# Cross-attention and a product-key expert layer: the one-hot products of the pick expansion stream 96 columns instead of 64

## The chip, the cores and the metric

The kernel runs on one core of a Trainium2 chip. The metric is the device time of one execution in microseconds, as the median of several runs. TensorE (PE, with its weight loads as PEld), VectorE (DVE), ScalarE (ACT) and GpSimd (POOL) run their own instruction streams and meet at semaphores; SyncE (SP) issues the DMAs.

## The reference

For each of 16 batches of 256 tokens, with width 256:

```python
x = x + attention(layernorm(x), ctx, w_q, w_k, w_v)        # one head, causal, f32
xn = rmsnorm(layernorm(x)) * norm_w
q = (xn @ w_q.T).reshape(b, t, 8, 2, 128)
sim1, sim2 = q[..., 0, :] @ keys[:, :, 0].T, q[..., 1, :] @ keys[:, :, 1].T   # 64 keys each
s1, i1 = top_k(sim1, 8); s2, i2 = top_k(sim2, 8)
fs, pk = top_k(s1[..., :, None] + s2[..., None, :], 8)     # 8 picks of each of 8 heads
fi = index of the picked expert, i1 * 64 + i2              # 4096 experts
hidden = gelu(xn . expert_down[fi]) * relu(fs)
x = x + sum over heads and picks of hidden * expert_up[fi]
```

## The kernel before, in words

The kernel gathers no expert. It computes all 4096 experts densely and multiplies each by a weight that is zero where the token has not picked it. So for every batch it needs S, the weight of every expert for every token: 128 partitions (half of the expert's code) by 32 expert tiles by 256 tokens, kept in `s_all`.

**The pick expansion** makes S on TensorE, and it is the part that the change touches. The 64 picks of a token, for two tokens (t = 0 and 1, one from each half of the batch), lie along the 128 partitions. `hot_a` is a one-hot of the low code of each pick (128 columns for a token pair), and `hot_b` is the pick's weight times a one-hot of the expert tile j (32 columns for t = 0, 32 for t = 1, and each as a high and a low f16 part). For one token pair, the product of `hot_a` (the weights loaded into the array) with `hot_b` (the moving operand, 64 columns, L1017) is S for that pair. The two parts are accumulated, so a pair takes two products, each with its own weight load. 16 pairs form a group, there are 8 groups a batch and 16 batches: 16 x 8 x 16 x 2 = 4096 products.

Eight pairs share one PSUM bank of 512 f32 columns (`s_ps`, two banks a group). Before the change the bank is laid out as (t, j, n), with n the pair. One product therefore writes 64 columns that lie 8 f32 (32 bytes) apart. ScalarE then reads the bank from end to end and stores it to `s_all` (L471).

**The order of the work** is written by hand. Every engine's program walks iterations `it` = 0 to 18, each with 16 slots k. In an iteration, different batches are at different stages: the attention and key scores of batch `it` (front), the picks and the expansion of batch `it - 1` (pick), and the dense expert layer of batch `it - 2` (dense), with a tail three batches behind. On TensorE a slot holds, in this order: 12 products with `expert_down` (L985, 256 columns each), a correction (L991, 512 columns), 12 products with `expert_up` (L967, L969), then in slots 7 to 14 one group of the expansion (L1017, 32 products), then the front's products (L1096 in slots 8 to 11). In slots 0 to 6 the `expert_up` products come after the front's.

On VectorE, `one_hot` builds the group's operands (L779, L783, L788), and it waits until the products of the group two before have ended, since `hot_a` and `hot_b` have two buffers each. TensorE waits for `hot_ready` (the operands) and for `s_stored` (ScalarE has emptied the banks of the group before). VectorE also does the searches for the top 8 (L686, L688, L704, L712) and the multiplication by S (L802). ScalarE does the gelu (L436) and the splits of the hidden values (L419, L426).

GpSimd builds the constants at the start (L363 to L379); `consts` is raised by the last of these, and TensorE and VectorE begin only after it.

Of the kernel before, what the change touches and what calls it, by code (L numbers as in the profile page):

```python
# [6 lines left out]
def cross_attention_and_expert_ffn(  # L7
# [27 lines left out]
    F32, F16 = mybir.dt.float32, mybir.dt.float16  # L35
    U16, I32 = mybir.dt.uint16, mybir.dt.int32
    ALU = mybir.AluOpType
    ACT = mybir.ActivationFunctionType
    X = mybir.AxisListType.X

    P = 128
    NBATCH, NTOK, D = x.shape
    NT = NTOK // P
# [5 lines left out]
    NE = NEXP // P  # L49
# [3 lines left out]
    GT = 16  # L53
    HG = GT // 2
    NG = P // GT
    SLOTS = NPAIR
    TURN_AT = 5
    S_AT = (7, 8, 9, 10, 11, 12, 13, 14)
# [22 lines left out]
    with es:  # L81

        def sb(name, shape, dt=F32):
            return es.enter_context(nc.sbuf_tensor(name, shape, dt))
# [50 lines left out]
        token_scale = sb("token_scale", [P, 3, NT])  # L135
        hot_a = sb("hot_a", [P, 2, GT, P], F16)

        hot_b = sb("hot_b", [P, 2, GT, 2, NT * NE], F16)
        hot_j = sb("hot_j", [P, GT, NE], F16)

        work = hot_a[:, 0].rearrange("p c t -> p (c t)")
# [35 lines left out]
        s_ps = bank[4:6]  # L177
# [182 lines left out]
        @block.gpsimd  # L360
        def _(pool):
            st = Steps(pool, setup_pool)
            st.add(nc.gpsimd.memset(ident[:], 0.0))  # L363
            st.add(nc.gpsimd.memset(ident16[:], 0.0))
            st.add(nc.gpsimd.memset(minus16[:], 0.0))
            st.add(nc.gpsimd.memset(causal[:], 0.0))
            st.add(nc.gpsimd.memset(weights_t[:].rearrange("p c q t e -> p (c q t e)"), 0.0))
            st.add(nc.gpsimd.iota(col[:], [[1, P]], base=0, channel_multiplier=0,
                                  allow_small_or_imprecise_dtypes=True))
            st.met()  # L370
            for m, one in ((ident, 1.0), (ident16, 1.0), (minus16, -1.0)):
                st.add(nc.gpsimd.affine_select(out=m[:], in_=m[:], compare_op=ALU.not_equal, fill=one, base=0,
                                               pattern=[[-1, P]], channel_multiplier=1))
            for c in (0, 2 * P):
                st.add(nc.gpsimd.affine_select(out=causal[:, c : c + P], in_=causal[:, c : c + P],
                                               compare_op=ALU.is_ge, fill=NEG, base=0,
                                               pattern=[[-1, P]], channel_multiplier=1))
            st.met()
            nc.gpsimd.memset(newton[:], 0.0).then_inc(consts, 1)  # L379
            rmax = bass.bass_isa.ReduceOp.max  # L380
            pool.wait_ge(down_loaded, 16 * 3)
            for i in range(NCHUNK):
                if i == NCHUNK - 1:
                    pool.wait_ge(key_max_ready, 1)
                    nc.gpsimd.partition_all_reduce(key_scale, key_max, P, rmax).then_inc(key_max_shared, 1)
                tiles = slice(i * NE // NCHUNK, (i + 1) * NE // NCHUNK)
                nc.gpsimd.tensor_tensor(down_in[:, tiles], down_in[:, tiles],
                                        norm_row.unsqueeze(1).to_broadcast([P, NE // NCHUNK, D]),
                                        ALU.mult).then_inc(down_normed, 1)


            pool.wait_ge(experts_max_ready, 1)
            nc.gpsimd.partition_all_reduce(all_max, up_max, P, rmax).then_inc(experts_max_shared, 1)

            pool.wait_ge(scales_ready, 1)
            nc.gpsimd.tensor_tensor(up_in, up_in, up_scale.unsqueeze(1).to_broadcast([P, NE, D]),
                                    ALU.mult).then_inc(up_scaled, 1)
            for i in range(NG):
                tiles = slice(i * NE // NG, (i + 1) * NE // NG)
                pool.wait_ge(up_hi_ready, i + 1)  # L400
                nc.gpsimd.tensor_tensor(up[:, tiles, 1, :], up_in[:, tiles], up[:, tiles, 0, :],
                                        ALU.subtract).then_inc(up_lo_ready, 1)
# [3 lines left out]
        def _(act):  # L406
# [22 lines left out]
            def body(it, stages):  # L429
                for k in range(SLOTS):  # L430
# [16 lines left out]
                    if "pick" in stages:  # L447
                        b = it - 1
                        if k == TURN_AT:
                            act.wait_ge(picks_turned, b + 1)  # L450
                            after(act, hot_ready, b * NG)
                            turned = s_ps[0][:].bitcast(F16)
                            nc.scalar.activation(
                                codes_t[:].rearrange("p q t e -> p (q t) e"),
                                turned[:, 0 : 2 * P].unsqueeze(2).to_broadcast([P, 2 * P, 2]), ACT.Copy)
                            for t in range(NT):
                                rows = slice(t * NPICK, (t + 1) * NPICK)
                                w = nc.scalar.activation(
                                    weights_t[rows, :, :, t, :],
                                    turned[rows, 2 * P : 4 * P].rearrange("p (q t) -> p t q", q=2).unsqueeze(  # L460
                                        3).to_broadcast([NPICK, P, 2, 2]), ACT.Copy)
                            w.then_inc(picks_t_ready, 1)
                        if k in S_AT:
                            g = S_AT.index(k)
                            if g == 0:
                                after(act, w_ready, (b - 1) * NPAIR)
                            act.wait_ge(s_filled, b * NG + g + 1)
                            tiles = s_all[:, (it + 1) % 2].rearrange("p j (t n) -> p t j n", t=NT)
                            for half in range(2):
                                at = g * GT + half * HG  # L470
                                s = nc.scalar.activation(  # L471
                                    tiles[:, :, :, at : at + HG],
                                    s_ps[half][:].rearrange("p (t j n) -> p t j n", t=NT, n=HG), ACT.Copy,
                                    scale=s_scale[:, 0:1])
                            s.then_inc(s_stored, 1)
                    if "front" in stages:
# [73 lines left out]
        def _(dve):  # L550
# [220 lines left out]
            def one_hot(g, b, hot):  # L771

                if g == 0:
                    dve.wait_ge(picks_t_ready, b + 1)
                after(dve, s_filled, b * NG + g - 1)
                cols = slice(g * GT, (g + 1) * GT)
                pairs = lambda c: c.rearrange("p (c e) -> p c e", e=2)
                every = lambda q, n: codes_t[:, q, cols].unsqueeze(2).to_broadcast([P, GT, n // 2, 2])
                hot.add(nc.vector.tensor_tensor(  # L779
                    hot_a[:, g % 2].rearrange("p t (c e) -> p t c e", e=2), every(0, P),  # L780
                    pairs(col[:]).unsqueeze(1).to_broadcast([P, GT, P // 2, 2]), ALU.is_equal))
                after(dve, hot_ready, b * NG + g)
                hot.add(nc.vector.tensor_tensor(  # L783
                    hot_j[:].rearrange("p t (c e) -> p t c e", e=2), every(1, NE),
                    pairs(col[:, 0:NE]).unsqueeze(1).to_broadcast([P, GT, NE // 2, 2]), ALU.is_equal))
                hot.met()
                runs = [P, GT, 2 * NT, NE]
                nc.vector.tensor_tensor(  # L788
                    hot_b[:, g % 2].rearrange("p t q (z c) -> p t (q z) c", z=NT),
                    hot_j[:].unsqueeze(2).to_broadcast(runs),  # L790
                    weights_t[:, cols].rearrange("p t q z e -> p t (q z) e").unsqueeze(3).to_broadcast(
                        [P, GT, 2 * NT, NE // 2, 2]), ALU.mult).then_inc(hot_ready, 1)
# [106 lines left out]
        def _(pe):  # L899
# [73 lines left out]
            def body(it, stages):  # L973
                for k in range(SLOTS):
# [21 lines left out]
                    if "pick" in stages:  # L996
# [9 lines left out]
                        if k in S_AT:  # L1006
                            g = S_AT.index(k)
                            pe.wait_ge(hot_ready, b * NG + g + 1)
                            if g == 0:
                                pe.wait_ge(picks_t_ready, b + 1)  # L1010
                            else:
                                pe.wait_ge(s_stored, b * NG + g)
                            for i in range(GT):

                                o = s_ps[i // HG][:].rearrange("p (j t) -> p j t", t=HG)
                                for part in range(2):
                                    m = mm(o[:, :, i % HG], hot_a[:, g % 2, i, :], hot_b[:, g % 2, i, part, :],  # L1017
                                           start=(part == 0), stop=(part == 1))
                            m.then_inc(s_filled, 1)
                    if "front" in stages:  # L1020
                        front(it, k)
# [101 lines left out]
```

## Time and profile before

| | us |
|---|---|
| median of 3 runs | 1368.07 |
| lowest and highest | 1367.02, 1371.62 |
| the profiled execution, its own time | 1369.66 |
| its span in the trace | 1367.8 |
| TensorE busy (matmul) | 1225.5 |
| VectorE busy | 1125.0 |
| ScalarE busy | 831.3 |

The span has three stretches. Until about 189 us the weights are prepared and the first batches fill the pipeline, with VectorE and the loads setting the pace and TensorE at either of its two clock levels. From 189 to about 1310 us the iterations repeat every 75.6 us. The last stretch drains the dense stage. A matmul's "mean ns" is its latency, not the time for which it holds the engine: consecutive matmuls overlap, so the pace is read from a row with many of them (start, length and count).

### The profile page before, as it was taken

What the parts mean: (1) busy time and instruction counts of PE and PEld (TensorE: products, weight loads), DVE (VectorE), ACT (ScalarE), POOL (GpSimd) and SP (SyncE); (2) the same over time, 40 slices, a digit from 0 to 9 for tenths busy, and PEclk for the clock granted to TensorE, in tenths of its full rate; (3) what the DMA queues carried; (4) which work ended last, traced back from release to release, by engine and by line L of the source; (5) the groups of instructions that cost most, each with busy time, mean ns of one, the idle gap of its engine ahead of it and who ended that gap; (6) DMA issues with size and microseconds to landing.
All of it is one profiled execution on the core that took longest, in us unless ns stands there. A gap on an engine that the chain in (4) does not pass through costs nothing.

```text
span 1367.8 us, 30673 instructions
## 1 busy us (share of the span) xinstructions
PE 1225.5 (90%) x11816; PEld 1034.9 (76%) x11816; DVE 1125.0 (82%) x4060; ACT 831.3 (61%) x1648; POOL 56.6 (4%) x31
## 2 busy tenths in 40 slices
PE   6045579999999999999999999999999999999998
PEld 5024467878888888878788887878788878877887
DVE  2298999888888899888888889988888888889732
ACT  2044356676666666676666676666766666765665
POOL 1404410000000000000000000000000000000000
PEclk9556689999999999999999999999999999999999
DMA  9800000000000000000000000000000000000000
GB/s 228 152 0 8 8 9 10 1 25 2 24 2 24 2 17 10 2 24 2 24 2 24 1 24 2 17 9 2 24 2 24 2 24 2 9 2 9 2 9 9
DMA packets 25810, 26.47 MB, mean 19 GB/s; under 512 B 1216, under 2 KB 25664, under 8 KB 25664
## 3 DMA queue, kind: packets, MB, share of 16 engines
q1 hardware_dynamic: 25664, 24.52, 7.6%
q8 instruction: 93, 1.52, 0.5%
q14 instruction: 53, 0.43, 0.1%
HBM read 20.32 MB, written 4.19 MB: 18 GB/s over the span
## 4 chain that ended last, share of the span: by engine, by line
PE 68%; DVE 15%; ACT 7%; issue 6%; DMA 2%; SPq 2%; DVEq 0%; ACTq 0%
PE bank L985 20%; PE bank L1017 16%; PE bank L967 12%; PE bank L969 6%; PE bank L1096 5%; PE bank L991 3%; DMA s_all<-in_L_ffn_expert_up 2%; PE bank L1055 2%; SPq L313 2%; PE bank L1036 2%; DVE top_at L686 1%; ACT L436 1%; PE bank L1062 1%; ACT L493 1%; ACT w_lo L426 1%
## 5 line engine op out<-in xcount | busy, mean ns | idle before, releaser
L985 PE MATMUL bank<-z,down_t 128*128 128x256 f16 x3072 | 381.3, 274 | 8.6 <-ACT w_lo L426 8.6
L967 PE MATMUL bank<-up,w_hi 128*128 128x256 f16 x2048 | 350.0, 273 | 2.9 <-DVEq L824 2.9
L985 PEld LDWEIGHTS bank<-z,down_t 128*128 128x128 f16 x3072 | 296.9, 99 | 64.6 <-ACT w_lo L426 15.7
L436 ACT ACTIVATE bank<-bank,gelu_scale 128x256 f32<-128x256 f32 x512 | 208.1, 444 | 182.5 <-PE bank L985 180.1
L471 ACT ACTIVATE s_all<-bank,s_scale 128x512 f32<-128x512 f32 x256 | 162.1, 684 | 195.5 <-PE bank L1017 195.5
L969 PE MATMUL bank<-up,w_lo 128*128 128x256 f16 x1024 | 279.6, 273 | 0.0
L1017 PE MATMUL bank<-hot_b,hot_a 128*128 128x64 f16 x4096 | 256.0, 249 | 15.1 <-DVE hot_b L788 11.8
L1017 PEld LDWEIGHTS bank<-hot_b,hot_a 128*128 128x128 f16 x4096 | 243.6, 125 | 21.9 <-DVE hot_b L788 14.4
L967 PEld LDWEIGHTS bank<-up,w_hi 128*128 128x128 f16 x2048 | 200.5, 98 | 51.1 <-issue 3.2
L802 DVE TENSOR_TENSOR bank<-bank,s_all 128x512 f32<-128x512 f32 x256 | 177.2, 692 | 62.7 <-ACT bank L436 52.9
L779 DVE TENSOR_TENSOR hot_a<-codes_t,col 128x2048 f16<-128x2048 f16 x128 | 157.9, 1234 | 43.5 <-PE bank L1017 42.1
L419 ACT ACTIVATE w_hi<-bank 128x512 f16<-128x512 f32 x256 | 154.8, 605 | 38.3 <-DVE bank L802 36.6
L788 DVE TENSOR_TENSOR hot_b<-hot_j,weights_t 128x2048 f16<-128x2048 f16 x128 | 158.5, 1239 | 4.4
L426 ACT ACTIVATE w_lo<-bank 128x512 f16<-128x512 f32 x256 | 153.0, 598 | 1.0 <-PE bank L991 1.0
L1096 PE MATMUL bank<-keys_q,z 128*128 128x512 f16 x384 | 97.4, 393 | 42.3 <-DVE z L870 42.3
L969 PEld LDWEIGHTS bank<-up,w_lo 128*128 128x128 f16 x1024 | 100.4, 98 | 11.7
L991 PE MATMUL bank<-w_hi,minus 128*128 128x512 f16 x256 | 97.2, 380 | 6.6 <-ACT w_hi L419 5.0
L686 DVE FIND_INDEX8 top_at<-top,sims 128x8 uint16<-128x64 f32 x512 | 100.1, 218 | 0.0
L1096 PEld LDWEIGHTS bank<-keys_q,z 128*128 128x128 f16 x384 | 37.4, 109 | 75.6 <-DVE keys_q L579 42.5
L688 DVE MAX8 top<-sims 128x8 f32<-128x64 f32 x512 | 67.8, 210 | 0.5 <-DVE top_at L686 0.5
L783 DVE TENSOR_TENSOR hot_j<-codes_t,col 128x512 f16<-128x512 f16 x128 | 55.4, 433 | 0.0
L855 DVE SCALAR_TENSOR_TENSOR x<-bank,inv_sum,x_in 128x256 f32<-128x256 f32 x32 | 14.0, 479 | 46.6 <-issue 38.9
(121 smaller groups left out, 1137.4 us busy)
## 6 DMA issues: line engine op xcount, KB each, us to landing
x_in<-in_x SPq DMA_DIRECT2D x16, 256.0 KB, 2.7
q_t<-in_ctx SPq DMA_DIRECT2D x16, 256.0 KB, 2.9
s_all<-in_L_ffn_expert_down SPq DMA_DIRECT2D x2, 2048.0 KB, 22.4
s_all<-in_L_ffn_expert_up SPq DMA_DIRECT2D x2, 2048.0 KB, 32.4
out_dram<-x SPq DMA_DIRECT2D x16, 256.0 KB, 2.2
up<-in_L_ffn_w_q SPq DMA_DIRECT2D x1, 2048.0 KB, 10.8
up<-in_L_ffn_keys SPq DMA_DIRECT2D x2, 256.0 KB, 5.8
up<-in_L_xattn_w_q SPq DMA_DIRECT2D x1, 256.0 KB, 2.8
```

What stands on the lines that cost most here:

```text
L419: nc.scalar.activation(w_hi[:, n % WBUF].rearrange("p e t -> p (e t)"), h_ps[n % HBUF][:], ACT.Copy).then_inc(w_hi_ready, 1)
L426: nc.scalar.activation(w_lo[:, n % WBUF].rearrange("p e t -> p (e t)"), h_ps[n % HBUF][:], ACT.Copy).then_inc(w_lo_ready, 1)
L436: g = nc.scalar.activation(tile, tile, ACT.Gelu, scale=gelu_scale[:, 2 * k + e : 2 * k + e + 1])
L471: s = nc.scalar.activation(tiles[:, :, :, at : at + HG], s_ps[half][:].rearrange("p (t j n) -> p t j n", t=NT, n=HG), ACT.Copy, scale=s_sc ...
L779: hot.add(nc.vector.tensor_tensor(hot_a[:, g % 2].rearrange("p t (c e) -> p t c e", e=2), every(0, P), pairs(col[:]).unsqueeze(1).to_broad ...
L788: nc.vector.tensor_tensor(hot_b[:, g % 2].rearrange("p t q (z c) -> p t (q z) c", z=NT), hot_j[:].unsqueeze(2).to_broadcast(runs), weights ...
L802: nc.vector.tensor_tensor(tile, tile, s_all[:, of % 2, 2 * j : 2 * j + 2, :].rearrange("p e t -> p (e t)"), ALU.mult).then_inc(w_ready, 1)
L967: mm(acc[t], w_hi[:, (n - UP_LAG) % WBUF, e, cols], up[:, 2 * j + e, part, :], start=(j == 0 and e == 0 and t == 0 and part == 0), stop=Fa ...
L969: u = mm(acc[t], w_lo[:, (n - UP_LAG) % WBUF, e, cols], up[:, 2 * j + e, 0, :], start=False, stop=last, skip_group_check=True)
L985: h = mm(h_ps[n % HBUF][:, e * NTOK : (e + 1) * NTOK], down_t[:, gp, a, j * P : (j + 1) * P], z16[:, (it + 1) % 3, zp, a, :], start=(e == ...
L1017: m = mm(o[:, :, i % HG], hot_a[:, g % 2, i, :], hot_b[:, g % 2, i, part, :], start=(part == 0), stop=(part == 1))
L1096: m = mm(f_ps[c][:, :], z16[:, b % 3, zp, a, t * P : (t + 1) * P], keys_q[:, kp, a, c * BANK : (c + 1) * BANK], start=(j == 0), stop=(j == ...
```

## The change

The bank is now laid out as (j, n, t): 16 columns for each tile j, two for each pair. A product names three of the 16, which are its own pair's two and one of the neighbouring pair's, and runs over the 32 tiles for each of the three. So it streams 96 columns, and neighbours in the stream lie 16 f32 (64 bytes) apart in the bank. The third set of 32 is multiplied with zeros, and is added to the neighbour's columns. In `hot_b` each part of a pair is now a row of 96 columns: 32 zeros and the 64 values. Pairs 0 to 6 stream their 64 values and the 32 zeros at the head of the next row; pair 7 streams its own zeros first. Only the first product of a bank has `start`, and only the last has `stop`. The zeros are written once, by a memset of 6208 f16 columns on GpSimd ahead of `consts`. VectorE writes the same 2048 values into rows 96 apart, and ScalarE reads the bank with a step of two columns. The counts of all other instructions and their order are as before.

```diff
+    WIDE = 3 * 32
-        hot_b = sb("hot_b", [P, 2, GT, 2, NT * NE], F16)
+        hot_b = sb("hot_b", [P, 2, GT * 2 * WIDE + NE], F16)
...
+            st.add(nc.gpsimd.memset(hot_b[:], 0.0))
...
                                     tiles[:, :, :, at : at + HG],
-                                    s_ps[half][:].rearrange("p (t j n) -> p t j n", t=NT, n=HG), ACT.Copy,
+                                    s_ps[half][:].rearrange("p (j n t) -> p t j n", t=NT, n=HG), ACT.Copy,
...
                 nc.vector.tensor_tensor(
-                    hot_b[:, g % 2].rearrange("p t q (z c) -> p t (q z) c", z=NT),
+                    hot_b[:, g % 2, 0 : GT * 2 * WIDE].rearrange("p (q c) -> p q c", c=WIDE)[:, :, NE:WIDE].rearrange(
+                        "p q (z c) -> p q z c", z=NT),
...
-                                o = s_ps[i // HG][:].rearrange("p (j t) -> p j t", t=HG)
+                                n = i % HG
+                                o = s_ps[i // HG][:].rearrange("p (j c) -> p j c", c=NT * HG)
+                                first = NT * n - (1 if n == HG - 1 else 0)
                                 for part in range(2):
-                                    m = mm(o[:, :, i % HG], hot_a[:, g % 2, i, :], hot_b[:, g % 2, i, part, :],
-                                           start=(part == 0), stop=(part == 1))
+                                    at = (2 * i + part) * WIDE + (0 if n == HG - 1 else NE)
+                                    m = mm(o[:, :, first : first + 3].rearrange("p j c -> p c j"), hot_a[:, g % 2, i, :],
+                                           hot_b[:, g % 2, at : at + WIDE].rearrange("p (c j) -> p c j", j=NE),
+                                           start=(n == 0 and part == 0), stop=(n == HG - 1 and part == 1),
+                                           skip_group_check=True)
```

## Rows read from the trace of the kernel before

**Rows 1.** The page: busy time by engine, and the slices of TensorE and its clock.

```profile
PE 1225.5 (90%) x11816; PEld 1034.9 (76%) x11816; DVE 1125.0 (82%) x4060; ACT 831.3 (61%) x1648; POOL 56.6 (4%) x31
...
PE   6045579999999999999999999999999999999998
...
PEclk9556689999999999999999999999999999999999
```

**Rows 2.** Busy time by stretch (start:end, length, engines, clock): an iteration; an expansion slot.

```profile
901.90:977.50 75.60, 73.54 (x732) 62.69 (x731) 66.92 (x252) 49.87 (x100) 0.00 (x0) 1.00 0.04 12
...
750.00:756.00 6.00, 6.00 (x82) 5.47 (x80) 5.97 (x9) 4.48 (x9) 0.00 (x0) 1.00 0.01 3
```

**Rows 3.** Chain of waits that ended last, 750 to 830 us (start, us, what).

```profile
755.12 1.79 PE bank L1017 x32
...
758.21 1.31 PE bank L985 x12
```

**Rows 4.** Timeline of one group at full clock (start, us, engine, line, operands, count).

```profile
703.03 1.95 PE L1017 MATMUL bank<-hot_b,hot_a 128*128 128x64 f16 x32
704.79 1.50 PE L985 MATMUL bank<-z,down_t 128*128 128x256 f16 x12
```

**Rows 5.** Four lines' instructions: latency in ns, lowest/median/highest, first and last start.

```profile
L1017 PE MATMUL bank<-hot_b,hot_a x4096: 216/247/348, 146.2 to 1309.8; 128*128 128x64 f16 x196
...
L1003 PE MATMUL bank<-ident,picks x64: 219/219/314, 132.8 to 1267.9; 128*128 128x128 f16 x64
...
L985 PE MATMUL bank<-z,down_t x3072: 269/273/455, 186.5 to 1357.6; 128*128 128x256 f16 x192
...
L1096 PE MATMUL bank<-keys_q,z x384: 379/379/634, 74.0 to 1229.5; 128*128 128x512 f16 x192
```

**Rows 6.** Timeline: f16 products with 128 contiguous columns at full clock, then at half.

```profile
664.19 0.39 PE L1003 MATMUL bank<-ident,picks 128*128 128x128 f16 x4
...
132.76 0.61 PE L1003 MATMUL bank<-ident,picks 128*128 128x128 f16 x4 [3.35 <-DVEq L769]
```

**Rows 7.** Timeline: first loads of a group at half clock; first two products at full.

```profile
169.03 0.13 PEld L1017 LDWEIGHTS bank<-hot_b,hot_a 128*128 128x128 f16 x2 [6.65 <-DVE hot_b L788]
...
703.03 0.28 PE L1017 MATMUL bank<-hot_b,hot_a 128*128 128x64 f16 x2
```

**Rows 8.** Busy time of L1017 alone, 200 to 1260 us.

```profile
200.00:1260.00 1060.00, 218.56 (x3584) 208.34 (x3584) 1.00 0.04 11
```

**Rows 9.** Timeline, iteration 1: groups at half and full clock; clock by stretch.

```profile
146.18 3.59 PE L1017 MATMUL bank<-hot_b,hot_a 128*128 128x64 f16 x32 [1.61 <-DVE hot_b L788]
...
165.96 3.02 DVE L788 TENSOR_TENSOR hot_b<-hot_j,weights_t 128x2048 f16<-128x2048 f16 x1
...
127.00:155.00 28.00, 12.65 (x83) 10.37 (x84) 21.81 (x54) 8.60 (x16) 6.72 (x3) 0.51 0.03 10
```

**Rows 10.** Who waited for whom on PE, 750.3 to 826.3 us (total, times, longest).

```profile
PE bank L1036 <- DVE normed L554: 1.7, 1, 1.7
```

**Rows 11.** Timeline of the start: the memsets on POOL, who waits, and the loads' end.

```profile
1.14 0.42 POOL L366 MEMSET causal<- 128x384 bf16 x1
1.50 0.95 POOL L367 MEMSET weights_t<- 128x1024 f16 x1
...
4.75 1.94 PE L907 MATMUL bank<-ident,up 128*128 128x128 f32 x8 [4.75 <-POOL newton L379]
...
33.75 2.29 DVE L568 TENSOR_REDUCE w_lo<-sims 128x1 f32<-128x2048 f32 x1 [4.15 <-ACT sims L509]
...
60.90 4.42 DVE L606 TENSOR_REDUCE w_lo<-s_all 128x1 f32<-128x4096 f32 x1 [24.87 <-DMA s_all<-in_L_ffn_expert_up]
```

**Rows 12.** Lines on DVE and ACT that touch the new layouts, or resemble what they become.

```profile
L788 DVE TENSOR_TENSOR hot_b<-hot_j,weights_t x128: 1224/1224/3025, 144.9 to 1302.4; 128x2048 f16<-128x2048 f16 x128
...
L471 ACT ACTIVATE s_all<-bank,s_scale x256: 679/684/691, 149.8 to 1310.6; 128x512 f32<-128x512 f32 x128
...
L458 ACT ACTIVATE weights_t<-bank x32: 577/590/593, 133.9 to 1270.0; 64x512 f16<-64x512 f16 x32
```

## The prediction

> **What bounds the kernel now.** I read the page first: TensorE is busy for 90% of the span, and from the sixth slice on it stands at 9 tenths at the full clock [rows 1]. Next came the busy times by stretch. In an iteration of 75.6 us TensorE is busy for 73.54 us, VectorE for 66.92 and ScalarE for 49.87. In the slots with an expansion group TensorE has no gap at all (6.00 of 6.00 us), and VectorE hardly one (5.97) [rows 2]. The chain of waits confirms it: each group of L1017 lies on the chain with 1.79 us for 32 products, 56 ns each, between two other TensorE pieces [rows 3]. So what a product of L1017 holds TensorE for counts almost in full in the time, from 189 us to the last group at 1310 us. A price in that term is multiplied by 15 iterations x 8 groups x 32 = 3840 products (3584 of them in 200 to 1260 us alone, in 14 iterations, at clock 1.00 [rows 8]; the fifteenth runs up to 1309.8 [rows 5]). The first expansion, 256 products, falls into iteration 1, where VectorE sets the pace.
>
> **The products.** What matters is why 64 columns hold TensorE for 56 ns. The group takes 1.95 us of which the last product's latency is 0.25 us; so the step is 1.79 / 32 = 56 ns [rows 3, 4]. The 12 products of 256 columns behind it take 1.50 us, so (1.50 - 0.27) / 11 = 112 ns each, and 1.31 / 12 = 109 ns in the chain. That is 0.43 ns a column, the rate of the 2.4 GHz level. At that rate 64 columns need 27 ns. The other 29 ns must come from one of three causes, and they decide the result:
>
> (a) *The weight load is the limit.* Every product loads 128 columns of weights. If a load took 53 ns, the moving side would have 29 ns to spare, and 96 columns (40 ns) would fit under it. Against this stands a start at half clock: two weight loads of a group, started together, are both over 0.13 us after the first began [rows 7]. If a load held the path for 128 columns at the 1.2 GHz level (107 ns), the second would end 0.21 us or more after the first began. So the second load adds little to the first even there, and loads don't set the 56 ns.
>
> (b) *The scattered writes are the limit.* The 64 columns of a product lie 32 bytes apart in the bank, while those of the other lines are adjacent. The latencies fit a cost of two steps for each such column. Adjacent f16 products show 219 ns for 128 columns, 273 for 256 and 379 for 512 [rows 5], a line of 0.42 ns a column. It would give 192 ns for 64. L1017's lowest is 216, its first product in a group takes 219, so it looks like one of 128 columns. Its step looks so as well: four adjacent 128-column products take 0.39 us in all, (0.39 - 0.22) / 3 = 57 ns. At half clock, too, the two agree: (3.59 - 0.35) / 31 = 105 ns for L1017 [rows 9] against (0.61 - 0.31) / 3 = 100 to 107 for the adjacent 128 [rows 6], where 64 columns at 1.2 GHz would be 53. Twice the columns, at either clock.
>
> (c) *A floor.* A product with its own weight load may never hold the array for less than 128 steps. This fits the same rows, since no adjacent f16 product of under 128 columns is in the trace. The two first products of a group start only 28 ns apart (0.28 us for both, with 247 ns for the second [rows 7]): the reading of 64 columns isn't slowed, only what comes behind it. This fits (b) and (c).
>
> The changed product has 96 columns, all apart from one another (64 bytes). By (b) it holds the array for 192 steps, 80 + 3 = 83 ns, and so costs 27 ns more. By (a) and (c) it costs nothing more. I take (b), since it gives 2 x 64 = 128 with no coincidence, while the floor would have to lie just at twice the columns. The bounds are 0 and 27 ns from these two; and below nothing, if 64 bytes apart were written at the full rate: 96 columns need 43 ns then, 13 less than now.
>
> On this the Trainium skill, page "Advanced Engine Details and Errata", section "PSUM Cachelines", says that PSUM has lines of 8 bytes, and that every two consecutive elements should be contiguous for the best throughput, as other patterns slow matmuls significantly. The trace agrees with it in the 216 ns where a line of 0.42 ns a column gives 192. The page "TensorE: Matmul & The Clock Gate", section "LDWEIGHTS (loading the stationary operand)", speaks for the other side: it gives a load the time of its columns at 1.2 GHz, 107 ns here; by that the load would be the limit whatever the columns, and the change would cost nothing. The trace disagrees: the step is 56 ns, and two loads are over in 0.13 us.
>
> **The sum.** 3840 x 27 ns = 102.5 us (26.7 ns exactly: 64 steps at 2.4 GHz). All of it lies on the path, as the slots with a group have no idle TensorE time to hide it in [rows 2], and the 2.1 us that TensorE idles in an iteration lie in slots 0 to 6, mostly at the wait of L1036 for the front's `normed` (1.7 us [rows 10]), which stands ahead of the groups. In iteration 1, eight groups: at half clock a group takes 3.59 us, and would take 1.7 us more (32 x 53 ns). Two of those lie on the chain of waits, one behind the other, before 155 us; for the others VectorE with its slower writes (3.02 us for an L788 [rows 9]) sets the pace and hides a part. I take 3.5 us, from 1 to 8. Sum: +106 us.
>
> **GpSimd's memset.** 384 columns take 0.42 us and 1024 take 0.95 us [rows 11], 0.83 ns a column, so 6208 columns take about 5.2 us. `consts` comes at some 9.8 us instead of 4.6, and TensorE's first work and everything of the first front moves by 5 us. This is hidden: VectorE is done with the first key maximum at 36.0 us, and then idles 24.87 us until the load of `expert_up` has landed at 60.9 us. With the memset it is done at 41.2. Cost nothing; if that load were quicker by 20 us, it would be 5.2 us.
>
> **VectorE's and ScalarE's part.** L788 writes as many values in runs of 64 instead of one long run, at 1224 ns for 2048, 0.6 ns each [rows 12]. If it fell to the rate of the f32 reduction of as many columns (2.29 us [rows 11]), VectorE would have 8 x 1.07 = 8.5 us more in an iteration. I expect no change, since the runs stay long and aligned. And if (b) holds, TensorE's longer slot (0.85 us a group) hides most of such a loss. L471 now reads two columns apart. Another ScalarE copy that reads f16 values in permuted order from the same bank, L458, takes 590 ns for 512, no more than others, so I take 684 ns as before. 100 ns more in each of 16 would be 1.6 us on an engine that is idle for 25.7 us of an iteration. VectorE waits at L779 for the products, which come later, but it then has more slack than now.
>
> **The forecast.** The profiled execution took 1369.66 us for a span of 1367.8, and lies 1.6 us above the median of 1368.07. With +106: 1475.7 for such an execution, 1474 for the median. The likeliest case's own range is 1450 to 1490.
>
> **Rivals.**
> 1. *The floor (c), or the load (a): no change.* 96 columns need 43 ns, and fit under 56. The time is 1368, from 1364 to 1372. The rows can't separate it from (b), but only one of the two explains why it would be just 128. The chip's own price for under 128 adjacent columns isn't in the trace. 18%.
> 2. *Faster: the wider step is written at full rate.* If what costs is the distance of 32 bytes and not the scatter as such, then a product falls to 43 ns. TensorE gains 13.3 ns x 3840 = 51 us at most. But VectorE is busy for 5.97 of 6 us in the very slots, so it would take over; I expect a third to a half, 1343 to 1355, and 1317 if it hid nothing. It decides from a step below 53 ns on. Nothing in the trace speaks for it. 5%.
> 3. *VectorE becomes the limit.* L788 loses its rate, and (b) doesn't hold: 66.92 + 8.5 = 75.4 us a period on average, but the slots with groups are full already; there it adds up to 8.5 us x 15 = +128. From 1400 to 1496, if L788 takes over some 1.5 us. 4%.
> 4. *The scatter costs more than two steps*, because 64 bytes are further apart or since two products now meet in the same columns: at three steps 123 ns, +67 x 3840 = +257 us, 1630. 5%.
>
> **How the numbers follow.** The likeliest case has 68%, of which 64 in its own range. With the no-change case (18%) the range from 1364 to 1490 holds 82%, and some of rival 3; it has to be this wide since the two cases lie 106 us apart. What a measurement can tell from no change is about 0.3%, 4 us. Faster by more than that: rival 2 and a small part of rival 1, where the wider stream keeps TensorE at the full clock for longer in iteration 1 (it is at 0.51 in 127 to 155 us [rows 9]): 6%. Within: 16%. Slower: the rest, 78%, nearly all of it the likeliest case with rivals 3 and 4.
>
> **What would show it.** In the profile after, the median latency of L1017 would be 219 + 54 = about 273 to 300 ns (247 if nothing changed), a group in the timeline about 2.8 to 2.9 us instead of 1.95, its piece in the chain 2.6 us instead of 1.79. The period of an iteration would be 82.4 us instead of 75.6 and VectorE's busy time in it 66.9 as before. L788 stays at 1224 ns and L471 at 684; the memset is a row of some 5.2 us on POOL, with VectorE's L606 at 60.9 us as before. The prediction is wrong if a group still takes 1.95 us with a period of 75.6 us (rival 1), or if L779 or L788 stand between the TensorE pieces of the chain (rivals 2 and 3).

## The result

The changed kernel takes 1469.82 us in the median (1468.64 to 1472.47, 4 runs) against 1368.7 us before (now the median of 4 runs, where it was 1368.07 of 3): 1.074 times as long, with a 95% interval of 1.0715 to 1.0763. That is 101.1 us more, where 106 were forecast (1474 us). The profiled execution took 1472.47 us for a span of 1470.7, 102.9 us more than the span before.

The page after, busy times first, then its two groups of the expansion and the two lines that touch the new layouts on ScalarE and VectorE:

```profile
PE 1336.8 (91%) x11816; PEld 1145.5 (78%) x11816; DVE 1134.7 (77%) x4060; ACT 830.8 (56%) x1648; POOL 58.9 (4%) x32
...
L1023 PE MATMUL bank<-hot_b,hot_a 128*128 128x96 f16 x4096 | 364.0, 288 | 11.2 <-DVE hot_b L790 6.5
L1023 PEld LDWEIGHTS bank<-hot_b,hot_a 128*128 128x128 f16 x4096 | 344.8, 137 | 18.2 <-DVE hot_b L790 9.1
...
L473 ACT ACTIVATE s_all<-bank,s_scale 128x512 f32<-128x512 f32 x256 | 161.9, 683 | 300.0 <-PE bank L1023 300.0
...
L790 DVE TENSOR_TENSOR hot_b<-hot_j,weights_t 128x2048 f16<-128x2048 f16 x128 | 160.4, 1253 | 4.4
```

TensorE is busy for 111.3 us more than before [rows 1], 108 of them in this one line (256.0 us before, 364.0 now). VectorE and ScalarE are busy as long as before within 1%: the copy of a bank (now L473) still takes 684 ns in the median although it reads every second column, and the product into `hot_b` (now L790) 1225.

An iteration and an expansion slot (start:end, length, then PE, PEld, DVE, ACT and POOL busy with counts, clock), which answer to [rows 2]:

```profile
964.50:1047.00 82.50, 80.45 (x732) 69.59 (x730) 67.17 (x252) 49.89 (x101) 0.00 (x0) 1.00 0.04 11
...
755.00:761.00 6.00, 6.00 (x64) 5.55 (x63) 5.85 (x45) 3.60 (x9) 0.00 (x0) 1.00 0.01 3
```

TensorE's gap in an iteration is 2.05 us, as it was, and its busy time rose by 6.91 us. The timeline of one group, and then its piece in the chain of waits, against [rows 3, 4]:

```profile
755.57 2.80 PE L1023 MATMUL bank<-hot_b,hot_a 128*128 128x96 f16 x32
```

```profile
755.74 2.64 PE bank L1023 x32
758.38 1.31 PE bank L988 x12
```

2.64 us for 32 products are 82.5 ns each, where 1.79 us gave 56. From the timeline it is (2.80 - 0.29) / 31 = 81 ns, where (1.95 - 0.25) / 31 gave 55: the same 26 ns more. And the latencies, against the first of [rows 5]:

```profile
L1023 PE MATMUL bank<-hot_b,hot_a x4096: 242/287/442, 145.6 to 1412.6; 128*128 128x96 f16 x196
```

The lowest rose from 216 to 242 ns, which is again 26 to 27 ns, or 64 steps at 2.4 GHz.

### The profile page after: what moved, and what is told of

Same layout as the page of the kernel before. It is cut to its first block, busy times and chain, and to the rows that moved or that the text cites. A ratio compares the mean times of both kernels' runs of the same rounds, so it can differ in the third digit from the quotient of the medians.

```text
span 1470.7 us, 30674 instructions
## 1 busy us (share of the span) xinstructions
PE 1336.8 (91%) x11816; PEld 1145.5 (78%) x11816; DVE 1134.7 (77%) x4060; ACT 830.8 (56%) x1648; POOL 58.9 (4%) x32
## 3 DMA queue, kind: packets, MB, share of 16 engines
q8 instruction: 93, 1.52, 0.4%
## 4 chain that ended last, share of the span: by engine, by line
PE 72%; DVE 11%; ACT 7%; issue 6%; DMA 2%; SPq 2%; DVEq 0%; ACTq 0%
PE bank L1023 23%; PE bank L988 19%; PE bank L970 12%; PE bank L972 6%; PE bank L1104 5%; PE bank L994 3%; DMA s_all<-in_L_ffn_expert_up 2%; PE bank L1063 2%; SPq L314 1%; PE bank L1044 1%; PE bank L1070 1%; ACT L438 1%; ACT L495 1%; ACT w_lo L428 1%; ACT bank L438 1%
## 5 line engine op out<-in xcount | busy, mean ns | idle before, releaser
L1023 PE MATMUL bank<-hot_b,hot_a 128*128 128x96 f16 x4096 | 364.0, 288 | 11.2 <-DVE hot_b L790 6.5
L1023 PEld LDWEIGHTS bank<-hot_b,hot_a 128*128 128x128 f16 x4096 | 344.8, 137 | 18.2 <-DVE hot_b L790 9.1
L473 ACT ACTIVATE s_all<-bank,s_scale 128x512 f32<-128x512 f32 x256 | 161.9, 683 | 300.0 <-PE bank L1023 300.0
L790 DVE TENSOR_TENSOR hot_b<-hot_j,weights_t 128x2048 f16<-128x2048 f16 x128 | 160.4, 1253 | 4.4
## 6 DMA issues: line engine op xcount, KB each, us to landing
x_in<-in_x SPq DMA_DIRECT2D x16, 256.0 KB, 2.8
q_t<-in_ctx SPq DMA_DIRECT2D x16, 256.0 KB, 2.9
out_dram<-x SPq DMA_DIRECT2D x16, 256.0 KB, 2.2
up<-in_L_ffn_keys SPq DMA_DIRECT2D x2, 256.0 KB, 5.4
up<-in_L_xattn_w_q SPq DMA_DIRECT2D x1, 256.0 KB, 2.8
```

The costliest lines, as they stand in the source:

```text
L473: s = nc.scalar.activation(tiles[:, :, :, at : at + HG], s_ps[half][:].rearrange("p (j n t) -> p t j n", t=NT, n=HG), ACT.Copy, scale=s_sc ...
L790: nc.vector.tensor_tensor(hot_b[:, g % 2, 0 : GT * 2 * WIDE].rearrange("p (q c) -> p q c", c=WIDE)[:, :, NE:WIDE].rearrange("p q (z c) -> ...
L1023: m = mm(o[:, :, first : first + 3].rearrange("p j c -> p c j"), hot_a[:, g % 2, i, :], hot_b[:, g % 2, at : at + WIDE].rearrange("p (c j) ...
```

## The experiments

The case for two steps per scattered column rested on one form alone, 64 columns 32 bytes apart. In all runs below the work and its order are those of one of the two kernels, but for the edit shown. "Of before" is measured against 13 runs of the kernel before, taken beside each set of runs (median 1369.5 and 1369.4 us). The step is the time from one product of the expansion to the next within a group: the group's length less the last product's latency, over the number of steps.

### 64 adjacent columns

```diff
-                                    s_ps[half][:].rearrange("p (t j n) -> p t j n", t=NT, n=HG), ACT.Copy,
+                                    s_ps[half][:].rearrange("p (n t j) -> p t j n", t=NT, n=HG), ACT.Copy,
...
-                                o = s_ps[i // HG][:].rearrange("p (j t) -> p j t", t=HG)
+                                o = s_ps[i // HG][:].rearrange("p (n c) -> p n c", n=HG)
...
-                                    m = mm(o[:, :, i % HG], hot_a[:, g % 2, i, :], hot_b[:, g % 2, i, part, :],
+                                    m = mm(o[:, i % HG, :], hot_a[:, g % 2, i, :], hot_b[:, g % 2, i, part, :],
```

> The kernel before, with the bank laid out as (n, t, j): a product of 64 columns writes 64 adjacent columns, and ScalarE reads the bank with a step of 64 columns in its innermost run. Nothing else differs. Theory S (a column that isn't adjacent to the one before it costs two steps of the array): the step between products falls from 56 ns to 64 / 2.4 + 2.5 = 29 ns, or to what the weight load then sets, below 56; the first product of a group shows 192 ns of latency. TensorE gains up to 27 ns x 3840 = 103 us, but VectorE is busy 66.9 us in an iteration and nearly all of the time in the slots with groups, so the time would be between 1290 and 1345 us. Rival N (a product of few columns with a load of its own costs two steps a column wherever it writes, or 128 at least): 56 ns, 216 ns, 1368 us. If ScalarE's reads with a step of 256 bytes are slower, L471 shows it, with 684 ns before.

Measured: 1292.02 us, 0.944 of before (0.943 to 0.946). Its latencies, and a group in the timeline:

```profile
L1017 PE MATMUL bank<-hot_b,hot_a x4096: 192/193/242, 145.3 to 1230.9; 128*128 128x64 f16 x196
```

```profile
651.14 1.10 PE L1017 MATMUL bank<-hot_b,hot_a 128*128 128x64 f16 x32
```

(1.10 - 0.19) / 31 = 29 ns, and 192 ns of latency, both just as the line of 0.42 ns a column gives for 64 columns. So neither a floor of 128 steps nor the weight load made the 56 ns; the place of the columns in the bank did. ScalarE's copy, which now reads with a step of 64 columns, shows 685 ns in the mean, as before.

The time fell by 77 us and not by the 102 that 3840 x 26.7 ns would give. The period of an iteration is 70.60 us, 5.0 less than before instead of 6.8, because waits take the rest. The iteration, and TensorE's waits in it (total in us, times, longest):

```profile
783.90:854.50 70.60, 66.36 (x728) 55.62 (x727) 66.19 (x251) 49.46 (x99) 0.00 (x0) 1.00 0.04 13
```

```profile
PE bank L1036 <- DVE normed L554: 1.3, 1, 1.3
PE bank L967 <- DVEq L824: 1.2, 1, 1.2
PE bank L991 <- ACT w_hi L419: 0.9, 1, 0.9
PE bank L985 <- ACT w_lo L426: 0.8, 1, 0.8
```

TensorE now idles for 4.2 us of an iteration, against 2.06 before [rows 2]; the wait for `out_ready` (raised at L824) and the one for `w_hi` are absent from the iteration of 826 to 902 us before.

### 96 adjacent columns

```diff
-                                    s_ps[half][:].rearrange("p (j n t) -> p t j n", t=NT, n=HG), ACT.Copy,
+                                    s_ps[half][:].rearrange("p (n t j) -> p t j n", t=NT, n=HG), ACT.Copy,
...
-                                o = s_ps[i // HG][:].rearrange("p (j c) -> p j c", c=NT * HG)
+                                o = s_ps[i // HG][:].rearrange("p (c j) -> p c j", j=NE)
...
-                                    m = mm(o[:, :, first : first + 3].rearrange("p j c -> p c j"), hot_a[:, g % 2, i, :],
+                                    m = mm(o[:, first : first + 3, :], hot_a[:, g % 2, i, :],
```

> The changed kernel, zeros and 96 columns as they are, but with the bank laid out as (n, t, j), so that the 96 columns of a product are adjacent. Theory S: 96 / 2.4 + 2.5 = 43 ns a product in place of 82.5, and less than the 56 ns of the kernel before with its 64 columns; a time between 1300 and 1350 us. Rival N: 82.5 ns and 1470 us. If the accumulation onto the neighbour's columns cost anything of itself, the step would lie above 43 ns.

Measured: 1317.93 us, 0.963 of before (0.961 to 0.965).

```profile
667.67 1.52 PE L1023 MATMUL bank<-hot_b,hot_a 128*128 128x96 f16 x32
```

(1.52 - 0.21) / 31 = 42 ns. This is the changed kernel with its zeros, its overlapping sums and its memset, and it is faster than the kernel before, which streams two thirds of the columns. So the accumulation onto a neighbour's columns costs nothing by itself, and the rows of `hot_b` that lie 96 apart cost nothing either. The zeros cost 13 ns a product in adjacent columns and 27 in scattered ones.

### 64 columns 64 bytes apart

```diff
-                                    s_ps[half][:].rearrange("p (t j n) -> p t j n", t=NT, n=HG), ACT.Copy,
+                                    s_ps[half][:].rearrange("p (j n t) -> p t j n", t=NT, n=HG), ACT.Copy,
...
-                                o = s_ps[i // HG][:].rearrange("p (j t) -> p j t", t=HG)
+                                o = s_ps[i // HG][:].rearrange("p (j n t) -> p n t j", n=HG, t=NT)
...
-                                    m = mm(o[:, :, i % HG], hot_a[:, g % 2, i, :], hot_b[:, g % 2, i, part, :],
+                                    m = mm(o[:, i % HG], hot_a[:, g % 2, i, :], hot_b[:, g % 2, i, part, :].rearrange("p (t j) -> p t j", t=NT),
```

> The kernel before with its 64 columns and no zeros, but in the changed kernel's layout (j, n, t): the columns of a product lie 64 bytes apart instead of 32. Theory S: 56 ns, 1368 us, as before. Rival D (the distance of 64 bytes is what costs in the changed kernel, and the zeros fit beside it): more than 56 ns; in the changed kernel 82.5 / 96 = 0.86 ns a column would be 55 ns here as well, so D predicts a step clearly off 56 only if the price isn't in proportion to the columns.

Measured: 1368.93 us, 0.9997 of before (0.9986 to 1.0007, over 8 runs), with groups of 1.95 us and 216 ns of lowest latency:

```profile
L1017 PE MATMUL bank<-hot_b,hot_a x4096: 216/247/348, 144.4 to 1308.9; 128*128 128x64 f16 x196
```

32 or 64 bytes between columns is the same. The layout's change alone is free; the changed kernel's loss is the 32 additional columns, at the scattered price.

### Pairs, with the moving operand read in turned order

```diff
-                                    s_ps[half][:].rearrange("p (t j n) -> p t j n", t=NT, n=HG), ACT.Copy,
+                                    s_ps[half][:].rearrange("p (j n t) -> p t j n", t=NT, n=HG), ACT.Copy,
...
-                                o = s_ps[i // HG][:].rearrange("p (j t) -> p j t", t=HG)
+                                o = s_ps[i // HG][:].rearrange("p (j n t) -> p n j t", n=HG, t=NT)
...
-                                    m = mm(o[:, :, i % HG], hot_a[:, g % 2, i, :], hot_b[:, g % 2, i, part, :],
+                                    m = mm(o[:, i % HG], hot_a[:, g % 2, i, :], hot_b[:, g % 2, i, part, :].rearrange("p (t j) -> p j t", t=NT),
```

> The kernel before in layout (j, n, t), with the 64 columns streamed in the order (j, t): every two neighbours in the stream are adjacent in the bank (one aligned pair of 8 bytes), then comes a jump of 64 bytes. The moving operand is read with a step of 64 bytes in turn, which is the one thing besides. Theory S in the form that a pair of adjacent columns is written at once: 29 to 35 ns a product, as with 64 adjacent columns, and 1290 to 1345 us. In the form that each jump costs one more step: 96 steps, 43 ns. If adjacency over longer runs is needed or the turned read costs: 56 ns or more, and 1368 us or more.

Measured: 1392.35 us, 1.017 of before (1.015 to 1.019).

```profile
705.82 2.14 PE L1017 MATMUL bank<-hot_b,hot_a 128*128 128x64 f16 x32
```

(2.14 - 0.22) / 31 = 62 ns a product. The run changes two things, the write into pairs and the read in turned order, and the figure fits none of the forms of the theory. The next two runs take one each.

### The turned read alone

As the run before, but with the bank as (n, j, t), so that the 64 columns are adjacent.

```diff
-                                    s_ps[half][:].rearrange("p (j n t) -> p t j n", t=NT, n=HG), ACT.Copy,
+                                    s_ps[half][:].rearrange("p (n j t) -> p t j n", t=NT, n=HG), ACT.Copy,
...
-                                o = s_ps[i // HG][:].rearrange("p (j n t) -> p n j t", n=HG, t=NT)
+                                o = s_ps[i // HG][:].rearrange("p (n j t) -> p n j t", n=HG, t=NT)
```

> The kernel before, with the 64 columns written adjacent, layout (n, j, t), and the moving operand read in the turned order (j, t), each column 64 bytes from the one before it, as in the run with pairs. It separates the read from the write there. If the turned read is what made 62 ns a product, the step is 62 ns here too and the time about 1392 us. If the read is free and the jumps between pairs cost, the step is 29 ns and the time 1292 us.

Measured: 1391.61 us, 1.016 of before (1.014 to 1.018).

```profile
705.83 2.14 PE L1017 MATMUL bank<-hot_b,hot_a 128*128 128x64 f16 x32
```

This is again 62 ns a product, so the read is the whole cost: 0.97 ns for each moving column that lies 64 bytes from the one before it, against 29 / 64 = 0.45 ns for adjacent ones. And it doesn't follow TensorE's clock. Here is a group at half clock (granted clock 0.50 in 144 to 148 us), for this run, and then for the 64 adjacent columns:

```profile
144.96 2.16 PE L1017 MATMUL bank<-hot_b,hot_a 128*128 128x64 f16 x32 [1.61 <-DVE hot_b L788]
```

```profile
145.27 1.89 PE L1017 MATMUL bank<-hot_b,hot_a 128*128 128x64 f16 x32 [1.62 <-DVE hot_b L788]
```

The turned read keeps its 2.1 to 2.2 us at either level. The adjacent group goes from 1.10 to 1.89 us, (1.89 - 0.24) / 31 = 53 ns, as 64 columns at 1.2 GHz. The scattered write of the kernel before doubled as well, from 56 to 105 ns [rows 9].

### Pairs, read straight

```diff
-                                s = nc.scalar.activation(
-                                    tiles[:, :, :, at : at + HG],
-                                    s_ps[half][:].rearrange("p (t j n) -> p t j n", t=NT, n=HG), ACT.Copy,
-                                    scale=s_scale[:, 0:1])
+                                for t in range(NT):
+                                    s = nc.scalar.activation(
+                                        tiles[:, t, :, at : at + HG].rearrange("p (jh jl) n -> p jh jl n", jl=2),
+                                        s_ps[half][:].rearrange("p (jh n t jl) -> p t jh jl n", t=NT, n=HG, jl=2)[:, t],
+                                        ACT.Copy, scale=s_scale[:, 0:1])
...
-                                o = s_ps[i // HG][:].rearrange("p (j t) -> p j t", t=HG)
+                                o = s_ps[i // HG][:].rearrange("p (jh n t jl) -> p n t jh jl", n=HG, t=NT, jl=2)
...
-                                    m = mm(o[:, :, i % HG], hot_a[:, g % 2, i, :], hot_b[:, g % 2, i, part, :],
+                                    m = mm(o[:, i % HG], hot_a[:, g % 2, i, :], hot_b[:, g % 2, i, part, :].rearrange("p (t jh jl) -> p t jh jl", t=NT, jl=2),
```

> Pairs without a turned read: the moving operand is read straight, and the bank is laid out as (j pair, n, t, j in the pair), so that every two neighbours in the stream fill one aligned pair of 8 bytes, with a jump of 128 bytes to the next. ScalarE's copy of a bank is split in two instructions, which costs it some 8 x 2 x 0.2 us more in an iteration and no TensorE time. If what costs is each pair of 8 bytes opened (two steps of the array for one, whether one or two columns go to it), the step is 64 / 2.4 + 2.5 = 29 ns, and a whole run of 64 adjacent ones gains nothing over pairs. If each jump costs one more step: 96 steps, 43 ns. If pairs don't help: 56 ns. Time: about 1292 to 1300, 1318 or 1369 us.

Measured: 1294.5 us, 0.945 of before (0.943 to 0.947).

```profile
L1018 PE MATMUL bank<-hot_b,hot_a x4096: 192/193/261, 145.7 to 1234.2; 128*128 128x64 f16 x196
```

```profile
659.25 1.10 PE L1018 MATMUL bank<-hot_b,hot_a 128*128 128x64 f16 x32
```

29 ns and 192 ns, the same as with a run of 64. The jump of 128 bytes after every pair costs nothing. In these runs what costs two steps is a column that comes without a neighbour in its 8 bytes of the bank. The Trainium skill, page "Advanced Engine Details and Errata", section "PSUM Cachelines", says that every two consecutive elements should be contiguous for the best throughput. The runs agree, and put the price at one more array step for each column that comes alone. The same section has any non-contiguous pattern slow matmuls significantly; here the pairs, which jump after every second column, take the 29 ns of one adjacent run. No run here put a pair at an odd column, so whether it must be aligned stays open, and so does the price of columns 8 or 16 bytes apart. ScalarE's copy in two halves isn't free as work (858.7 us busy in all, 831.0 with 64 adjacent columns), but ScalarE had the room.

### The memset alone

```diff
             st.add(nc.gpsimd.memset(causal[:], 0.0))
+            st.add(nc.gpsimd.memset(hot_b[:], 0.0))
+            st.add(nc.gpsimd.memset(hot_a[:, 0], 0.0))
```

> The kernel before with the changed kernel's memset alone: 6144 f16 columns cleared on GpSimd ahead of the constants (in two instructions, into buffers that are overwritten later). Nothing else. Theory: hidden behind the load of expert_up; the time stays within 0.1% of 1369.5 us, the idle time before the first maximum of expert_up shrinks. Rival: TensorE's and VectorE's later start carries on to the end, +5.2 us, 0.4%.

Measured: 1369.71 us, 1.0004 of before (0.9994 to 1.0014, over 10 runs). The first maximum of `expert_up`, where the start waits for the load, in this run, and then in the changed kernel together with the memset and the work ahead of it:

```profile
62.72 4.42 DVE L608 TENSOR_REDUCE w_lo<-s_all 128x1 f32<-128x4096 f32 x1 [21.46 <-DMA s_all<-in_L_ffn_expert_up]
```

```profile
1.50 5.28 POOL L368 MEMSET hot_b<- 128x6208 f16 x1
...
38.49 13.53 POOL L389 TENSOR_TENSOR s_all<-s_all,w_hi 128x2048 f32<-128x2048 f32 x3 [28.68 <-DMA s_all<-in_L_ffn_expert_down]
38.57 9.08 DVE L556 TENSOR_SCALAR normed<-x,mean_var,rstd 128x256 f32<-128x256 f32 x2
47.57 2.27 DVE L570 TENSOR_REDUCE w_lo<-sims 128x1 f32<-128x2048 f32 x1
...
60.69 4.42 DVE L608 TENSOR_REDUCE w_lo<-s_all 128x1 f32<-128x4096 f32 x1 [10.85 <-DMA s_all<-in_L_ffn_expert_up]
```

In the kernel before [rows 11] and in these two the load lands at 60 to 63 us, so the 5.3 us are hidden. In the changed kernel the cover was thinner than the prediction had it.

### Halves of 32 adjacent columns

Against the run with 64 adjacent columns:

```diff
-                                    m = mm(o[:, i % HG, :], hot_a[:, g % 2, i, :], hot_b[:, g % 2, i, part, :],
-                                           start=(part == 0), stop=(part == 1))
+                                    for t in range(NT):
+                                        tj = slice(t * NE, (t + 1) * NE)
+                                        m = mm(o[:, i % HG, tj], hot_a[:, g % 2, i, :], hot_b[:, g % 2, i, part, tj],
+                                               start=(part == 0 and t == 0), stop=(part == 1), skip_group_check=True)
```

> The kernel with 64 adjacent columns, but every product split into two of 32 adjacent columns, with a weight load each: 8192 products. It prices the weight load: if a load fits under 32 columns, a half takes 32 / 2.4 + 2.5 = 16 ns, two take 32 ns and the time is a little over 1292 us. If a load holds the path longer, a half takes that time: two at 25 to 29 ns would be 50 to 58 ns, and the time 1340 to 1375 us. At 56 ns each, a floor of 128 steps for a product with a load of its own, the time would be near 1600 us; but 29 ns with 64 columns speaks against that already.

Measured: 1348.78 us, 0.985 of before (0.983 to 0.986).

```profile
702.22 1.76 PE L1019 MATMUL bank<-hot_b,hot_a 128*128 128x32 f16 x64
```

(1.76 - 0.18) / 63 = 25 ns for a product of 32 columns with a weight load of its own. By the line through the other forms (29 ns for 64 columns, 42 for 96) 32 columns would be 16. So at 32 columns something else sets the pace; the run can't tell whether it is the load or a floor for the product. From 64 adjacent columns on the columns decide.

## Why the prediction came out as it did

- **The price of a product: as forecast.** 82.5 ns against 83, from two steps a scattered column. The layouts with their steps settle the cause: 56 ns for 64 columns at 32 or 64 bytes, 29 ns in one run or in pairs, 42 ns for 96 adjacent ones. Causes (a) and (c) are out: a product with its own load went down to 29 and 25 ns.
- **The count and the path: as forecast.** The period is 82.42 us where 82.4 were named: between the first groups of iterations 2 and 15 each of the 13 periods is 6.8 us longer than before. All of it lay on the path, as TensorE's gap of 2.05 us an iteration stayed what it was.
- **The latency: inside the range by luck.** It was to be "219 + 54", but 64 steps are 27 ns, not 54. The lowest rose by 26 (216 to 242). The median of 287 lies in the named 273 to 300 only since most products of a group show more than the lowest (247 against 216 before, 287 against 242 now).
- **Iteration 1: too high.** 3.5 us were taken, from 1 to 8. Its first group starts 0.56 us earlier than before (145.62 against 146.18) and the first of iteration 2 1.9 us later (223.0 against 221.1). The first group paid what was forecast; the second had been at half clock too, but was at the full one now (before, then after):

```profile
151.22 3.57 PE L1017 MATMUL bank<-hot_b,hot_a 128*128 128x64 f16 x32 [1.45 <-ACT s_all L471]
```

```profile
145.62 5.30 PE L1023 MATMUL bank<-hot_b,hot_a 128*128 128x96 f16 x32 [1.61 <-DVE hot_b L790]
152.37 2.80 PE L1023 MATMUL bank<-hot_b,hot_a 128*128 128x96 f16 x32 [1.45 <-ACT s_all L473]
```

The granted clock in 151 to 155 us was 0.94, and 0.53 before. Whether the wider stream did that isn't shown: in the runs with the memset alone and with 64 columns 64 bytes apart, whose groups take as long as before, the second group was at full clock as well. There the first group of iteration 2 starts at 221.1 and 219.2 us, so 2 us in this term are within what runs with equal groups differ by.

- **The step that failed is the factor of 15.** The last of the 14 periods between iterations 2 and 16 grew by 5.5 us only, 1.3 less than the others (76.9 us between first groups, against 71.4). In the two runs just named it is 71.1 and 72.6 us, so the size of the miss is uncertain, but 76.9 is less than 6.8 us above each of the three. The longer groups seem to cover some of TensorE's waits there, which no run tried alone. In that period they are, before and then after:

```profile
PE bank L967 <- DVEq L824: 2.9, 1, 2.9
PE bank L991 <- ACT w_hi L419: 0.8, 2, 0.5
```

```profile
PE bank L970 <- DVEq L827: 2.1, 1, 2.1
PE bank L994 <- ACT w_hi L421: 0.5, 1, 0.5
```

- With these two the span's 102.9 us are accounted for: 1.9 + 13 x 6.82 + 5.5 + 6.8 for the last eight groups. The medians lie 101.1 us apart, 1.7 less than the two profiled executions; that and the 0.6 us by which the median before rose are the rest of the distance from 1474 to 1470.
- **The memset: hidden, but by less than said.** It took 5.28 us (5.2 forecast) and TensorE began at 9.96 us. VectorE's key maximum ended at 49.8 us and not at 41.2, and the idle time before the load's landing fell from 24.87 to 10.85 us. What was missed is what the later start collides with: two f32 normalisations, 0.73 us for both in the run with the memset alone, took 9.08 us, 4.58 each, and they ran just while GpSimd was multiplying `expert_down` in three instructions of 4.5 us. With the memset alone they began at 34.08 us, before GpSimd. The run with 96 adjacent columns shows half of it: there the first began at 38.98 us, ahead of GpSimd's start at 39.19, and took 0.41 us, the second began behind it and took 4.60:

```profile
38.98 4.93 DVE L556 TENSOR_SCALAR normed<-x,mean_var,rstd 128x256 f32<-128x256 f32 x2
```

The prediction's price for a load that is quicker by 20 us, 5.2 us, doesn't follow from its own figures: of 24.87 us 4.87 would be left, which cover all but 0.3.

- **Rival 2 was priced wrongly.** It gave a product of 43 ns a third to a half of its gain, since VectorE is busy for 5.97 of 6 us in the slots. The run with 96 adjacent columns has 42 ns and 1318 us, all of the 51 us. The 6 us were one stretch, read as all of them. From an iteration's first group to its eighth, in the kernel before, with 96 and with 64 adjacent columns (the third figure with a count is VectorE):

```profile
750.33:787.88 37.55, 37.55 (x426) 31.98 (x425) 33.73 (x101) 24.54 (x48) 0.00 (x0) 1.00 0.01 2
```

```profile
724.67:759.23 34.56, 34.56 (x425) 28.98 (x424) 33.06 (x97) 24.73 (x49) 0.00 (x0) 1.00 0.01 2
```

```profile
712.91:744.48 31.57, 31.57 (x425) 25.99 (x424) 30.77 (x81) 24.48 (x48) 0.00 (x0) 1.00 0.01 2
```

VectorE had 3.8 us to spare there before, and the 3.0 us that the stretch lost at 42 ns fit into them. At 29 ns it is busy for all but 0.8 us although fewer of its instructions fall into the stretch, and a part of the gain was lost, 25 of 102 us, to waits on VectorE and ScalarE together.

## What to carry to other kernels

Lay out the bank so that at least every two consecutive columns of the stream are adjacent, as an aligned pair. Here that was worth 27 ns in each of 3840 products, 77 us of 1369, and with 64 adjacent columns the copy out of the bank took the other order for free. The moving operand is different, as its own step of 64 bytes cost more than the scattered write (62 against 56 ns): turn the data in the output's pattern or in the reader of the bank, not in the stream. And before columns are added because they seem to fit under a load, compare the lowest latency of the form with the line through the other forms. 216 ns where 192 were due were the sign that 64 columns cost as much as 128, though not yet whether the scatter or a floor made them do so. And read how full an engine is over all the slots in question: one stretch of 6 us with 5.97 busy hid 3.8 us to spare.

## What was not expected

- The read of a moving operand with a step of 64 bytes goes at 0.97 ns a column at both levels of TensorE's clock (62 ns for 64 columns), where the scattered write goes with the clock (56 and 105 ns).
- ScalarE's copy of a bank takes 684 ns whether it reads the bank straight, with a step of 2 columns or with one of 64.
- A product of 32 columns with a load of its own takes 25 ns.
- Two VectorE instructions on f32 took 4.58 us each in place of 0.41, about as long as one of the GpSimd multiplications of 4.5 us that ran beside them, while VectorE's maximum beside the third took its usual 2.27 us. Together with the later start this took 14 of the 25 us of cover. That the two engines got in each other's way is read from the overlap, in two runs; no run tried it alone.
